# State-space phase: both channel halves in one GpSimd product, input products a state ahead, skip term, residual and centring on TensorE

## What was changed

POOL's products take both halves in one instruction of 1024 elements a partition, the rows of B and C being broadcast over the halves. DVE's `dBx` does the same, reads its row from PSUM, and is placed one state ahead of its scans; PE picks the rows of B three states ahead instead of one. The gate moves from POOL to DVE and reads the sum in PSUM; the skip term that DVE added to it becomes a matmul that starts the sum. The residual becomes a matmul with the identity in the output projection, ACT copies the result, and centring is a matmul with identity minus mean; DVE's residual and centring go. The counters of the merged steps count once for both halves.

```diff
+            def start_sum(it, par):
+                for c in range(HALVES):
+                    if yz_ready.positive(it, c - 1):
+                        pe.wait_ge(yz_ready.sem, yz_ready.at(it, c - 1))
+                    pe.matmul(bank_y[c][:, :], skip[:, c, :], xc[:, par, c, :], start=True, stop=False)
             def accumulate(it, n):
+                pe.wait_ge(hc_ready.sem, hc_ready.at(it, n + 1))
                 for c in range(HALVES):
...
-                    pe.wait_ge(hc_ready.sem, hc_ready.at(it, k + 1))
                     pe.matmul(bank_y[c][:, :], const["ident"][:, :], hc[:, n % RING, c, :],
-                              start=(n == 0), stop=(n == NSTATE - 1)).then_inc(hc_used.sem, 1)
...
-            def project_out(it, clamped_count):
+                              start=False, stop=(n == NSTATE - 1)).then_inc(hc_used.sem, 1)
+            def project_out(it, q, clamped_count):
                 pe.wait_ge(yz_ready.sem, yz_ready.at(it, 2))
                 pe.wait_ge(clamped.sem, clamped_count)
                 for c in range(HALVES):
-                    mm = pe.matmul(bank_w[0][:, :], w_out[:, c, :], yz[:, c, :],
-                                   start=(c == 0), stop=(c == 1))
-                mm.then_inc(out_ps.sem, 1)
-
-            def mean(it):
+                    pe.matmul(bank_w[1][:, :], w_out[:, c, :], yz[:, c, :], start=(c == 0), stop=False)
+                pe.matmul(bank_w[1][:, :], const["ident"][:, :], xT[:, tokens(q)],
+                          start=False, stop=True).then_inc(out_ps.sem, 1)
+            def center(it):
                 pe.wait_ge(res_ready.sem, res_ready.at(it, 1))
-                pe.matmul(bank_w[1][:, :], const["mean"][:, :], res[:, :],
-                          start=True, stop=True).then_inc(mean_ready.sem, 1)
+                pe.matmul(bank_w[0][:, :], off_mean[:, :], res[:, :],
+                          start=True, stop=True).then_inc(cen_ready.sem, 1)
...
                 for n in range(NSTATE):
-                    if n == NSTATE - 1:
+                    if n + AHEAD >= NSTATE:
                         if more:
                             pe.wait_ge(bc_ready.sem, bc_ready.at(it + 1, 1))
-                            pick_row(it + 1, 1 - par, 0)
-                    elif not shared(n + 1):
-                        pick_row(it, par, n + 1)
+                            pick_row(it + 1, 1 - par, n + AHEAD - NSTATE)
+                    elif not shared(n + AHEAD):
+                        pick_row(it, par, n + AHEAD)
+                    if n == LAG:
+                        start_sum(it, par)
...
@@ -362,10 +369,10 @@
                         if n == 7:
                             project_dt(it + 1)
                     if n0 >= 1:
-                        if n == 13:
-                            project_out(it - 1, clamped.at(it + 1, 2) if more else 2 * (BASE + SEQS))
+                        if n == 12:
+                            project_out(it - 1, q - 1, clamped.at(it + 1, 2) if more else 2 * (BASE + SEQS))
                         if n == 14:
-                            mean(it - 1)
+                            center(it - 1)
                         if n == 15:
                             variance(it - 1)
...
+            def copy_res(it):
+                act.wait_ge(out_ps.sem, out_ps.at(it, 1))
+                if cen_ready.positive(it, 0):
+                    act.wait_ge(cen_ready.sem, cen_ready.at(it, 0))
+                act.activation(res[:, :], bank_w[1][:, :], ACT.Copy).then_inc(res_ready.sem, 1)
...
                 act.wait_ge(cen_ready.sem, cen_ready.at(it, 1))
-                act.activation(sq[:, :], cen[:, :], ACT.Square).then_inc(sq_ready.sem, 1)
+                act.activation(sq[:, :], bank_w[0][:, :], ACT.Square).then_inc(sq_ready.sem, 1)
...
-            def skip_sum(it, par):
+            def gate(it, par):
                 for c in range(HALVES):
                     ve.wait_ge(hc_used.sem, hc_used.at(it, NSTATE * HALVES))
-                    if yz_ready.positive(it, c - 1):
-                        ve.wait_ge(yz_ready.sem, yz_ready.at(it, c - 1))
-                    ve.scalar_tensor_tensor(out=y[:, c, :], in0=xc[:, par, c, :],
-                                            scalar=chan[:, c, TAPS + 2:TAPS + 3],
-                                            in1=bank_y[c][:, :], op0=ALU.mult, op1=ALU.add)\
...
-            def residual(it, q):
-                ve.wait_ge(out_ps.sem, out_ps.at(it, 1))
-                ve.tensor_tensor(res[:, :], bank_w[0][:, :], xT[:, tokens(q)], ALU.add).then_inc(res_ready.sem, 1)
...
-            def center(it):
-                ve.wait_ge(res_ready.sem, res_ready.at(it, 1))
-                ve.wait_ge(mean_ready.sem, mean_ready.at(it, 1))
-                ve.tensor_tensor(cen[:, :], res[:, :], bank_w[1][:, :], ALU.subtract).then_inc(cen_ready.sem, 1)
+                    ve.wait_ge(zs_ready.sem, zs_ready.at(it, c + 1))
+                    if out_ps.positive(it, 0):
+                        ve.wait_ge(out_ps.sem, out_ps.at(it, 0))
+                    ve.tensor_tensor(yz[:, c, :], bank_y[c][:, :], zs[:, par, c, :], ALU.mult).then_inc(yz_ready.sem, 1)
...
+                ve.tensor_tensor(dBx[:, o % 2, :, :], u[:, par, :, :],
+                                 bank_b[o % 2][:, :].unsqueeze(1).to_broadcast([P, HALVES, T]),
+                                 ALU.mult).then_inc(dBx_ready.sem, 1)
...
-                        for c in range(HALVES):
-                            ve.wait_ge(b_ready.sem, b_ready.at(it, o + 1))
-                            if h_ready.positive(it, 2 * before + c + 1):
-                                ve.wait_ge(h_ready.sem, h_ready.at(it, 2 * before + c + 1))
-                            ve.tensor_tensor(dBx[:, o % 2, c, :], u[:, par, c, :], bank_b[o % 2][:, :],
-                                             ALU.mult).then_inc(dBx_ready.sem, 1)
+                    if n == NSTATE - 1:
+                        if n0 < LAST:
+                            input_products(it + 1, 1 - par, 0)
+                    elif not shared(n + 1):
+                        input_products(it, par, n + 1)
...
+            def step_size(it, par):
+                pool.wait_ge(pos_ready.sem, pos_ready.at(it, 2))
+                pool.wait_ge(em_ready.sem, em_ready.at(it, 2))
+                pool.tensor_tensor(pos[:, :, :], pos[:, :, :], em[:, :, :], ALU.add).then_inc(sum_ready.sem, 1)
...
-                pool.tensor_tensor(delta[:, par, c, :], pos[:, c, :], excess[:, c, :], ALU.subtract)\
+                pool.tensor_tensor(delta[:, par, :, :], pos[:, :, :], excess[:, :, :], ALU.subtract)\
...
+                pool.tensor_tensor(u[:, par, :, :], delta[:, par, :, :], xc[:, par, :, :], ALU.mult)\
+                    .then_inc(u_ready.sem, 1)
...
-                for c in range(HALVES):
-                    pool.wait_ge(*b_landed(it, n))
-                    if h_ready.positive(it, 2 * (n - SHARED) + c + 1):
-                        pool.wait_ge(h_ready.sem, h_ready.at(it, 2 * (n - SHARED) + c + 1))
-                    pool.tensor_tensor(dBp[:, c, :], u[:, par, c, :], bsb[:, held(n), :], ALU.mult)\
...
-            def gate(it, par):
-                for c in range(HALVES):
...
-                    pool.tensor_tensor(yz[:, c, :], y[:, c, :], zs[:, par, c, :], ALU.mult).then_inc(yz_ready.sem, 1)
...
+                pool.tensor_tensor(dBp[:, :, :], u[:, par, :, :],
+                                   bsb[:, held(n), :].unsqueeze(1).to_broadcast([P, HALVES, T]), ALU.mult)\
+                    .then_inc(dBp_ready.sem, 1)
...
-                    if n == LAG and n0 >= 1:
-                        gate(it - 1, 1 - par)
-                    for c in range(HALVES):
-                        pool.wait_ge(*c_landed(it, n))
-                        pool.wait_ge(h_ready.sem, h_ready.at(it, n * HALVES + c + 1))
...
-                        pool.tensor_tensor(hc[:, n % RING, c, :], h[:, n % RING, c, :], csb[:, n % RING, :],
-                                           ALU.mult).then_inc(hc_ready.sem, 1)
...
+                    if n0 < LAST and n == 13:
+                        input_step(it + 1, 1 - par)
+                    pool.wait_ge(*c_landed(it, n))
+                    pool.wait_ge(h_ready.sem, h_ready.at(it, 2 * n + 2))
+                    if hc_used.positive(it, 2 * (n - RING) + 2):
+                        pool.wait_ge(hc_used.sem, hc_used.at(it, 2 * (n - RING) + 2))
+                    pool.tensor_tensor(hc[:, n % RING, :, :], h[:, n % RING, :, :],
+                                       csb[:, n % RING, :].unsqueeze(1).to_broadcast([P, HALVES, T]),
+                                       ALU.mult).then_inc(hc_ready.sem, 1)
+                    if n0 < LAST and n == 11:
+                        step_size(it + 1, 1 - par)
```

More of the change, by code:

```diff
@@ L65, in state_space_phase @@
     HELD = 2
+    AHEAD = 3
     OWN = NSTATE - NSTATE // SHARED
@@ L101, in state_space_phase @@
         hc = m.sb("hc", [P, RING, HALVES, T])
```

(159 more changed lines are left out.)

19 lines of the change are left out of this document (2 added, 17 removed).

## The computation

```python
xz = x @ W_in.T
xc, z = split(xz)                        # 256 channels each
xc = silu(causal_conv4(xc))
dlt, Bm, Cm = split(xc @ W_xproj.T)
delta = softplus(dlt @ W_dt.T + b_dt)
deltaA = exp(delta[..., None] * A)       # 16 states per channel
deltaBx = delta[..., None] * Bm[:, :, None, :] * xc[..., None]
h = deltaA * h + deltaBx                 # scan over the tokens
y = sum over states (h * c) + xc * D
out = (y * silu(z)) @ W_out.T
x = layernorm(x + out)
```

## The kernel as it stood

| what | us |
|---|---|
| time, median of three (lowest to highest) | 5376.64 (5364.94 to 5378.15) |
| the profiled execution's own time | 5370.4 |
| its span | 5368.6 |
| PE busy in the span | 4950.9 (92%) |
| DVE busy | 4277.4 (80%) |
| ACT busy | 3360.7 (63%) |
| POOL busy | 3971.3 (74%) |
| first state-space layer, first scan product at | 51.5 |
| last scan product of the second layer at | 5013.2 |

### Its profile

The page is one execution under the profiler, slowest core; times in us unless marked ns, Lnnn a source line. Parts: engine busy times, 40 slices in busy tenths (PEclk is TensorE's granted clock), DMA queues, the critical chain, the costliest instruction groups (busy, mean ns, idle before and its releaser), DMA issues. The chain is left out here.

```text
span 5368.6 us, 114180 instructions
## 1 busy us (share of the span) xinstructions
PE 4950.9 (92%) x35252; PEld 2591.7 (48%) x35252; DVE 4277.4 (80%) x7419; ACT 3360.7 (63%) x5714; POOL 3971.3 (74%) x3460
## 2 busy tenths in 40 slices
PE   7887699999999999999999999999999996888799
PEld 2333355555555555555555555555555552333344
DVE  6999588878888888887888888888888874999665
ACT  4665466766766676666666666676666664655233
POOL 6999578777777777777777777777787862999300
PEclk8999899999999999999999999999999997999899
DMA  2332434344333443334343344334433331222100
GB/s 87 88 84 83 113 100 102 95 103 111 94 97 97 109 105 96 95 100 111 97 102 100 94 113 103 92 95 111 105 95 99 100 79 43 87 83 86 49 8 8
DMA packets 335450, 485.79 MB, mean 90 GB/s; under 512 B 105048, under 2 KB 112716, under 8 KB 335060
## 3 DMA queue, kind: packets, MB, share of 16 engines
q1 hardware_dynamic: 335316, 484.44, 34.9%
HBM read 107.81 MB, written 3.15 MB: 21 GB/s over the span
## 5 line engine op out<-in xcount | busy, mean ns | idle before, releaser
L1488 POOL TENSOR_TENSOR at_qn<-at_t,at_rn 128x512 f32<-128x512 f32 x768 | 962.5, 1275 | 419.9 <-ACT at_rn L1215 252.2
L1223 ACT ACTIVATE at_pr<-at_sc 128x384 f32<-128x384 f32 x768 | 398.0, 518 | 743.7 <-DVE at_sc L1351 743.2
L1495 POOL TENSOR_TENSOR at_pr<-at_pr,at_rden 128x384 f32<-128x384 f32 x768 | 636.5, 829 | 296.0 <-DVE at_rden L1370 295.7
L1050 PEld LDWEIGHTS at_bank_s<-at_qk 64*64 64x64 f32 x12288 | 532.7, 133 | 584.1 <-issue 584.1
L1347 DVE TENSOR_REDUCE at_mx<-at_bank_s 128x4 f32<-128x384 f32 x768 | 420.7, 548 | 461.8 <-PE at_bank_s L1050 456.9
L1050 PE MATMUL at_bank_s<-at_qk 64*64 64x96 f32 x12288 | 678.3, 250 | 0.0
L691 POOL TENSOR_TENSOR s_hc<-s_h,s_csb 128x512 f32<-128x512 f32 x512 | 636.1, 1275 | 46.4 <-DVE s_h L594 32.0
L471 ACT ACTIVATE s_bank_d<-s_delta,s_decay 128x512 f32<-128x512 f32 x512 | 350.8, 689 | 396.1 <-DVE s_h L594 386.0
L1469 POOL TENSOR_TENSOR at_sq<-at_sq 128x512 f32<-128x512 f32 x384 | 487.9, 1271 | 138.6 <-ACT at_sq L1205 137.8
L317 PE MATMUL s_bank_y<-s_hc,ident 128*128 128x512 f32 x1024 | 531.9, 645 | 46.8 <-DVE s_y L550 32.7
L1078 PE MATMUL at_bank_o<-at_pT,at_vals 96*64 96x64 f32 x12288 | 528.6, 228 | 11.0 <-issue 9.1
(11 more groups left out here) (184 smaller groups left out, 9393.8 us busy)
## 6 DMA issues: line engine op xcount, KB each, us to landing
at_qk<-at_qn SPq DMA_DIRECT2D x1536, 128.0 KB, 2.4
at_vals<-at_vtok SPq DMA_DIRECT2D x384, 192.0 KB, 2.6
s_csb<-ssm_rows SPq DMA_DIRECT2D x256, 256.0 KB, 3.2
at_vals<-at_vtok SPq DMA_DIRECT2D x384, 128.0 KB, 2.5
at_vals<-at_vtok SPq DMA_DIRECT2D x288, 64.0 KB, 2.1
s_bsb<-ssm_rows SPq DMA_DIRECT2D x64, 256.0 KB, 4.2
at_xs<-xT SPq DMA_DIRECT2D x48, 128.0 KB, 2.3
at_w_qk<-in_at_w_qkv SPq DMA_DIRECT2D x96, 64.0 KB, 2.1
```

The costliest lines, as they stand in the source:

```text
L1050: mm = pe.matmul(bank_s[f][rows, i * KB:(i + 1) * KB], qk[rows, r, u, 0, LOOK + c:LOOK + c + QB], qk[rows, r, u, 1, c:c + KB], start=False ...
L1488: pool.tensor_tensor(qn[:, j, half, :], t[:, j, 2 * half, :], rn[:, :], ALU.mult)\
L1495: pool.tensor_tensor(p3, p3, rden[:, f, :].unsqueeze(2).to_broadcast([P, HALF, KB]), ALU.mult)\
```

## Forecast, written ahead of the run

POOL and DVE together were taken to bound the kernel, each falling to 58 to 59.5 us a pass from 62.1; about 59, or 3.2 us saved over 16 passes, is 51 us, giving 5326 us, range 5290 to 5355.

## Measured

The edit cost 0.85% of the run time.

The changed kernel took 5417.07 us (median of four runs, 5411.92 to 5421.80), the kernel before 5370.79 beside it (5364.62 to 5378.15). The ratio is 1.0085, with a 95% interval of 1.0065 to 1.0106. The forecast of 5326 us and its range, 5290 to 5355, lie on the other side.

What follows compares the result with a forecast made beforehand.

Steps and rivals of the forecast that it cites:

- making the product a state ahead hides part of the 1.3 us a pass that it waits for u: On DVE, placing the input product one state earlier was to hide part of its 1.3 us a pass waiting for u.
- ACT's stall of the decay stays: DVE's waiting for ACT's decay was to remain as before; no separate size was given.
- POOL's merged product at 2.40 to 2.46 us, its present idle added to it: On POOL, 23 merged products were to need 55 to 56.6 us a pass, 58 to 59.5 with present idle.
- The way to slower that the prediction named: POOL's 1024-element broadcast product at 2.75 us: pass about 65.5, kernel 5431 us; slower by over 0.3% had chance 0.08.
- DVE down to 58 to 59.5 us a pass: DVE's pass after losing residual, centring and some waiting, and merging dBx; the gate replaces the skip sum at about equal cost.
- 62.1 less 1.35, 0.75 and 1.2: DVE's pass less residual and centring (1.35 us), waiting for PE (0.75) and merged dBx pairs (1.2).
- DVE's 0.75 us of waiting for the output projection: DVE's wait for PE, 0.75 us a pass, was to disappear.
- the saving of 0.1 us by merging: Merging each pair of dBx products on DVE was to save perhaps 0.1 us, 1.2 us a pass.
- head and tail of the layers cancel: At layer ends, the tail loses a centring step and slow gate, the first product waits for both scans: about zero together.

## Afterwards

### Why the prediction was wrong

A pass, expected to fall from 62.1 to about 59 us, rose to 66.1. The main cause is the placing of DVE's input products a state ahead of their scans. Done alone on the kernel before, it cost 80 us (5451.08, ratio 1.0149); taken out of the changed kernel it gave back about 57 us by the ratios (5353.46, ratio 0.9978, where the change stands at 1.0085). In both, the distance at which PE picks the rows of B went with the order. The rest of the change is a gain in both settings, 12 us without this order and some 34 with it.

- **The step that failed: making the product a state ahead hides part of the 1.3 us a pass that it waits for u.** It did the reverse. The next pass's first product now stands ahead of scan 15, so DVE needs `u` one scan pair and one product earlier, while `u` comes out of a chain on POOL that starts with the `hc` product of state 11, and so with this pass's scan 11. DVE's wait for `u` went from 7.7 to 23.9 us in 400 us. Scan 15, 2.25 us, was work that covered the chain; it became work behind it. With that product alone put back behind scan 15 the kernel took 5385.40 us, and with POOL making `u` two products earlier 5383.42.
- **ACT's stall of the decay stays.** It grew: DVE waited 3.96 us for the decay in a pass after, against 2.99 before. The work on ACT between two decays, silu with its two table loads, is as long as before, 5.97 us from the first table load to the next decay in both; but the product that DVE used to make in it had already been made.
- **POOL's merged product at 2.40 to 2.46 us, its present idle added to it.** The first half was on the safe side: starts lie 2.32 us apart, so 23 of them take 53.4 us. The second half was wrong. Idle time of POOL is what the ring leaves: ahead of the `hc` products alone it rose from 16.6 to 74.2 us. The merged product also waits for both scans where POOL has caught up: with `hc` by halves again the kernel took 5396.62 us, though by the intervals the size of that gain is loose. The Trainium skill, in Perfetto Trace Analysis, section Optimizing Scalar/DVE Operations, says that grouping ScalarE's and VectorE's operations can raise the throughput of an engine that is saturated, and that where they are not saturated but make other engines wait, breaking instructions up may finish the work sooner. The run by halves agrees for GpSimd, which the change left busy for 325 of 400 us while VectorE waited 23.9 us for `u`: it gained 1.2 us a pass. The way to slower that the prediction named, a broadcast product at 2.75 us, did not come about.
- **DVE down to 58 to 59.5 us a pass.** Its terms give 58.8 at most: 62.1 less 1.35, 0.75 and 1.2. Yet even with every product in its own state, where DVE did not wait for `u`, the pass was 62.1 us. Three terms were off. DVE's 0.75 us of waiting for the output projection left DVE and came back through ACT: the copy of the residual stands in ACT's order ahead of the decay of state 14, and in that kernel waited 4.28 us for PE, so scan 14 stood for 1.56. PE had itself stood 6.15 us for one of DVE's products, and then ran four matmuls of the sum in 3.62 us at a granted clock of 0.50, ahead of the projection. The merged product, put straight ahead of its scan, leaves a gap of 0.19 us in about half of the states, as the first scan needs all of it. And the saving of 0.1 us by merging was 0.03 to 0.07: a merged product takes 1.11 to 1.14 us from start to the next start, two halves 1.17 to 1.18. With the halves of DVE's products restored too, the gap went and DVE's waits for ACT's decay rose by the same amount (5351.07 us). That points to ACT's order as what holds the pass at about 62 us there; it is not shown, as a copy of the residual placed later on ACT was not tried.

ACT's timeline of the kernel with every product in its own state shows the copy (L467) and the two decays behind it:

```profile
352.01 0.60 ACT L467 ACTIVATE s_res<-s_bank_w 128x512 f32<-128x512 f32 x1 [4.28 <-PE s_bank_w L330]
352.50 1.29 ACT L488 ACTIVATE s_bank_d<-s_delta,s_decay 128x512 f32<-128x512 f32 x2
```

And DVE of the same kernel, the scan that waited for them:

```profile
353.31 2.34 DVE L608 TENSOR_TENSOR_SCAN s_h<-s_bank_d,s_dBx 128x512 f32<-128x512 f32 x2 [1.56 <-ACT s_bank_d L488]
```

That head and tail of the layers cancel was a small miss: the second layer's tail gave 4.3 us. What the order alone costs on the kernel before, 6.1 us a pass, is nearly made up of its parts: scan 15 (2.25 us), one product (1.17) and the longer silu stall (1.2) make 4.6, and waits of DVE that the kernel before did not have, 3.6 us for PE's sum and 2.0 for ACT's logarithm in 400 us, about one more. About half a microsecond stays open. Not tried either: POOL's sum of the step size ahead of the `hc` product of state 11. In the changed kernel the inputs of the sum were there by 348.5 us, and POOL stood idle for 1.63 us just ahead of that product.

### What to carry to other kernels

Where work of the next pass is placed between the steps of this one, find the ring first: which value of the next pass starts from a late step of this one, and which engines carry it, by their order as well as by the data. Prefetching the consumer of that value across the edge does not make it earlier; it takes the work that covered the chain and puts it behind. Sums of busy time an engine plus "its present idle" are no forecast once the idle belongs to such a ring; walk the ring with the new order, and check each wait that is moved to another engine for what stands behind it in that engine's order.

### What the runs showed of the hardware

A GpSimd f32 product of 128x512 took 1273 ns and one of 128x1024, with a broadcast operand, 2352 to 2358; an estimate from the two is 2.12 ns an element and 0.19 us besides. Products of 128x1024 without a broadcast operand took 2340 to 2358 in the same kernel, so the broadcast costs nothing that shows. On DVE a scan that waits for the merged product just ahead of it starts 0.19 us after its end (6.9 us in 36 waits with every product in its own state). After 4.57 us in which PE waited for a product, four matmuls of the sum took 3.56 us where the next four took 1.88: the granted clock was 0.53 of full from 307.0 to 310.6 us, near the lower of its two levels (1.2 GHz), and 1.00 (2.4 GHz) from 311.3 to 313.2. The timeline of the kernel after, PE:

```profile
306.81 0.45 PE L308 MATMUL s_bank_b<-s_bc,s_pick 96*128 96x512 bf16 x1 [4.57 <-DVE s_dBx L586]
307.05 3.56 PE L321 MATMUL s_bank_y<-s_hc,ident 128*128 128x512 f32 x4
...
311.31 1.88 PE L321 MATMUL s_bank_y<-s_hc,ident 128*128 128x512 f32 x4
```
